# Attention over group-normalised tokens: TensorE's row sums move from behind the fourth score matmul of a slot to directly behind the value products

**Profiler page.** The page is one execution under the profiler, slowest core; times in us unless marked ns, Lnnn a source line. Parts: engine busy times, 40 slices in busy tenths (PEclk is TensorE's granted clock), DMA queues, the critical chain, the costliest instruction groups (busy, mean ns, idle before and its releaser), DMA issues.

```text
span 1885.0 us, 30321 instructions
## 1 busy us (share of the span) xinstructions
PE 1727.9 (92%) x9440; PEld 531.2 (28%) x9440; DVE 1156.5 (61%) x2022; ACT 1257.5 (67%) x2033; POOL 1182.0 (63%) x613
## 2 busy tenths in 40 slices
PE   3799999999998999999999999999989999999993
PEld 1233223323232232322323222332223223222220
DVE  2577767666666666656666656766656666666710
ACT  1247777866677676766868667786666768777781
POOL 3126767755676666666766666675567666767783
PEclk9989999998999999999999999999999999999995
DMA  2404141402414033151402314141151404132102
GB/s 67 73 1 79 30 89 41 91 20 58 86 46 85 27 74 56 48 94 49 80 18 75 67 47 85 41 88 26 53 91 46 85 20 90 23 78 43 58 19 73
DMA packets 74285, 109.28 MB, mean 58 GB/s; under 512 B 26176, under 2 KB 39040, under 8 KB 74112
## 3 DMA queue, kind: packets, MB, share of 16 engines
q1 hardware_dynamic: 74112, 107.13, 26.8%
HBM read 42.99 MB, written 12.98 MB: 30 GB/s over the span
## 4 chain that ended last, share of the span: by engine, by line
PE 71%; DMA 10%; SPq 8%; ACT 4%; issue 4%; DVE 2%; POOL 1%; ACTq 0%; POOLq 0%; DVEq 0%
PE max_ps L453 17%; PE heads_ps L543 16%; PE scores_ps L528 15%; PE sums_ps L558 9%; DMA k_stack<-qk_lo 8%; SPq L358 6%; ACT probs L681 3%; PE extra_ps L516 2%; PE extra_ps L511 2%; PE extra_ps L512 2%; PE extra_ps L513 2%; PE extra_ps L515 2%; DMA inv_rows<-inv_spread 1%; PE extra_ps L475 1%; PE extra_ps L474 1%
## 5 line engine op out<-in xcount | busy, mean ns | idle before, releaser
L825 DVE TENSOR_REDUCE half_max<-max_ps 128x1 f32<-128x512 f32 x1536 | 1012.1, 685 | 524.7 <-PE max_ps L453 489.2
L681 ACT ACTIVATE probs<-scores_ps,exp_scale 128x512 f32<-128x512 f32 x1536 | 995.4, 686 | 442.0 <-PE scores_ps L528 416.7
L751 POOL TENSOR_TENSOR prob_pairs<-probs 128x1024 f32<-128x1024 f32 x384 | 898.2, 2357 | 482.2 <-ACT probs L681 480.0
L528 PE MATMUL scores_ps<-q_stack,k_stack 98*128 98x512 f16 x1536 | 598.5, 391 | 77.5 <-ACT probs L681 61.4
L453 PE MATMUL max_ps<-k_stack,q_stack 96*128 96x512 f16 x1536 | 608.1, 398 | 4.2 <-DMA k_stack<-qk_lo 2.2
L543 PE MATMUL heads_ps<-probs,v_sb 128*32 128x512 f32 x3072 | 416.4, 615 | 0.0
L453 PEld LDWEIGHTS max_ps<-k_stack,q_stack 96*128 96x128 f16 x1536 | 150.5, 98 | 615.6 <-issue 514.9
L558 PE MATMUL sums_ps<-prob_pairs,ones 128*32 128x512 f32 x1536 | 215.3, 634 | 1.7 <-POOL prob_pairs L751 1.7
L528 PEld LDWEIGHTS scores_ps<-q_stack,k_stack 98*128 98x128 f16 x1536 | 151.8, 99 | 219.4 <-ACT probs L681 132.3
L740 POOL TENSOR_TENSOR x_res<-projected,x_res 96x512 f32<-96x512 f32 x64 | 81.1, 1267 | 82.3 <-ACT projected L613 82.3
L868 DVE TENSOR_TENSOR qk_lo<-extra_ps,qk_hi 128x512 f16<-128x512 f32 x96 | 66.0, 688 | 86.9 <-ACT qk_hi L601 84.7
(11 more groups left out here) (92 smaller groups left out, 1018.4 us busy)
## 6 DMA issues: line engine op xcount, KB each, us to landing
q_stack<-qk_hi SPq DMA_DIRECT2D x96, 128.0 KB, 4.4
k_stack<-qk_hi SPq DMA_DIRECT2D x96, 128.0 KB, 5.6
inv_sb<-inv_rows SPq DMA_DIRECT2D x48, 256.0 KB
x_res<-x SPq DMA_DIRECT2D x16, 768.0 KB, 5.4
out<-x_res SPq DMA_DIRECT2D x16, 768.0 KB, 4.8
x_sb<-x SPq DMA_DIRECT2D x16, 512.0 KB, 7.3
x_sb<-x SPq DMA_DIRECT2D x32, 256.0 KB, 8.7
q_stack<-qk_lo SPq DMA_DIRECT2D x48, 128.0 KB, 4.2
```

The costliest lines, as they stand in the source:

```text
L528: pe.matmul(scores_ps[:, u_bank(s, u), :], k_stack[0:SHIFTED, st.parity, h, P * tile:P * (tile + 1)], q_stack[0:SHIFTED, st.parity, h, HAL ...
L681: nc.scalar.activation(probs[:, a, s % RING, HALF * half:HALF * (half + 1)], scores_ps[:, u_bank(s, u), :], ACT.Exp, scale=exp_scale[:, 0: ...
L751: nc.gpsimd.tensor_tensor(prob_pairs[:, a, j % PAIR_RING, :], probs[:, a, (s - 1) % RING, :], probs[:, a, s % RING, :], ALU.add).then_inc( ...
L825: nc.vector.tensor_reduce(half_max[:, a, tile, half:half + 1], max_ps[:, bank, :], AX_X, ALU.max).then_inc(max_read[bank], 1)
```

**Timings so far.**

- median of 3 runs: 1878.63 us (1876.38 to 1881.58)
- the profiled execution: time, span: 1886.8 us, 1885.0 us
- mean granted TensorE clock: 0.96
- busy share PE, ACT, DVE, POOL: 92%, 67%, 61%, 63%
- chain that ended last: PE, DMA, SP's queue, ACT: 71%, 10%, 8%, 4%

**Computes.**

```python
x = x.reshape(B, C, N).transpose(0, 2, 1)          # of the group-normalised x; N = 1024
qkv = jnp.einsum('bnc,oc->bno', xt, qkv_w)
q, k, v = ...                                      # B, 6 heads, N, 32
attn = jnp.einsum('bhnd,bhmd->bhnm', q, k) * SCALE
attn = jax.nn.softmax(attn, axis=-1)
out = jnp.einsum('bhnm,bhmd->bhnd', attn, v)
out = jnp.einsum('bnc,oc->bno', out, proj_w) + proj_b
x = x + out
```

**Patch.** The row sums of a slot (`count`) are issued in unit 1, directly behind the value products (`weigh`), where they were issued in unit 3, behind the fourth score matmul and the second part of an extra. Nothing else is changed: the slots in which they are made, their operands and their waits stay the same.

```diff
-COUNT_UNIT, HEADS_UNIT, SUMS_UNIT = 3, 2, 3
+HEADS_UNIT, SUMS_UNIT = 2, 3
...
                         if u == 1:
                             if s == 0 and st.tail:
                                 weigh(st.b - 1, 1 - st.parity, SLOTS - 1)
                             elif s > 0 and st.attend:
                                 weigh(st.b, st.parity, s - 1)
+                            for j, par, q in st.due(s, PAIR_COUNTED, PAIR):
+                                count(j, q)
                         if u >= 2 and st.extra(s) is not None:
                             fill(st, s, u - 2)
-                        if u == COUNT_UNIT:
-                            for j, par, q in st.due(s, PAIR_COUNTED, PAIR):
-                                count(j, q)
                         if st.maxed(s) is not None:
                             row_max(st, s, u)
```

**Outcome.** The edit cost 0.56% of the run time.

The changed kernel takes 1889.46 us (median of 10 runs, 1880.70 to 1896.25), the kernel before 1878.54 us in the same comparison. The ratio is 1.0056, with a 95% interval of 1.0032 to 1.0080: slower by about 11 us, where no change or a small gain was forecast.

A forecast was written before the change was run, and what follows sets the result against it. TensorE, 92% busy, was taken to set the pace. The slots summed to 0.96 - 0.15 - 0.85, about zero a step; with a possible further 0.04 us a block saved, the forecast was 1874 us, range 1858 to 1897.

The forecast's parts named there:

- The idea that this wait would appear, and its size: TensorE's score matmuls after a slot without the block behind its fourth score matmul: a stall of 0.41 us, read from slot 10.
- The switch saved per block: Each of the 192 blocks of row sums: one switch between wide and narrow matmuls less, 0.17 us saved.
- the 0.09 us for entering the narrow block: Fourth score matmul ahead of the sums: takes 0.31 us against about 0.22 for a full matmul, so entering costs 0.09.
- The three slots with a transpose: Slots of a step with a transpose: it hides part of the stall, estimated net -0.05 us each.
- those with a projection: Five slots of a step with projections: they hide all of the stall, -0.17 us each, 0.85 us saved a step.
- the four bare slots: Slots 1, 9, 15 and 23 of a step: they get the stall, net +0.24 us each, 0.96 a step.
- the forecast's own sum of zero: Whole step: 0.96 - 0.15 - 0.85 us, about zero a step.
- a gain of 0.04 us a block: Switch at each block of sums: it may save a little more, 0.04 us a block, 8 us over 16 steps.
- The path to a loss that the prediction named, seven slots that stall: Sums' loads not hidden, transposes hide nothing: seven slots lose 0.32 us, five gain 0.09, +1.8 a step; chance of slower 0.33.
- the lower of the two times given for it, 1890 and 1907 us: Whole kernel on the path to a loss: about 1890 us with transposes hiding most, about 1907 with them hiding nothing.

**Why the prediction was wrong.**

The main cause: in the slots of a step without a projection the block of row sums, behind the fourth score matmul, gave ScalarE the microsecond that it needs to finish the exponentials for the next slot. With the block moved up, TensorE waits there. Moving the block in those slots alone made the kernel 1.0073 times as long (13.7 us), against 1.0056 (11 us) for the whole change; with exponentials of half the length in both kernels, which leaves 0.06 us of the 0.41 us of that wait in a bare slot, the whole change made it 31 us faster (1868.64 to 1837.76 us).

Point by point:

- **The idea that this wait would appear, and its size: right.** It was read from slot 10, which never had a block there: second score matmul of the next slot 1.74 us behind the third of this one, where six matmuls at 0.22 us take 1.33, so a stall of 0.41. The changed kernel has just these 1.74 us in slot 9.
- **The switch saved per block: about right in a bare slot, too large with a projection.** Forecast 0.17 us. The bare slots went from 3.94 to 4.13 us, +0.19: the stall of 0.41 less 0.22. The slots with projections gained 0.14. There the block had stood behind a 64-row matmul, which in slots 3, 17 and 19 has a gap of 0.32 us behind it whatever follows (the lines below are of slot 4 of the kernel before, where no block follows), so the 0.09 us for entering the narrow block was not to be had. The saving that is left there is that the sums start 0.89 us behind the value products and not 1.00, since their first loads are hidden. The Trainium skill, TensorE: Matmul & The Clock Gate, section "Step-by-step: what each phase is for", says that weight loads are pulled ahead of matmuls in flight where row groups do not conflict or the background buffer is the target; this trace agrees that they are pulled ahead, in slot 9 of image 6 with four loads of the sums at 813.74 us, beside the second half of the value products, and their matmuls from 814.17 on; which of the two conditions holds here it does not tell.

```profile
792.18 0.39 PE L516 MATMUL extra_ps<-xhat_b,w_lo 64*128 64x512 f16 x1
792.50 0.39 PE L453 MATMUL max_ps<-k_stack,q_stack 96*128 96x512 f16 x1
```

- **The three slots with a transpose: wrong sign.** The transpose was to hide most of the stall, for a net -0.05 us. It takes only 0.11 us of TensorE's time, so it hid 0.11 of the 0.41 us: 0.41 - 0.11 - 0.22 = +0.08, and slots 5 and 21 measured +0.08 and +0.07.
- **Slot 4 was missed.** It has no row sums and so was left out of the sum, yet it takes 4.36 us and not 4.13. Slot 3's block had also given ScalarE time for a normalisation (0.80 us) and a copy (0.57) queued behind its exponentials; now slot 4's start later: in image 6 its first exponential starts 1.10 us behind its score matmul and not 0.42, and slot 5's first two score matmuls wait. With short exponentials slot 4 does not change at all.
- **The sum and the step that failed.** With the measured sizes, slot 13 taken like the other two with a transpose, a step is 4 x 0.19 + 3 x 0.07 - 5 x 0.14 + 0.23 = +0.50 us, 8 us over 16 images, where the forecast had about zero. Three terms were mis-sized: the slots with a transpose came to +0.21 us a step and not -0.15, those with a projection to -0.70 and not -0.85, and slot 4, put at nothing, to +0.23; the four bare slots went the other way, +0.76 and not +0.96. And the forecast's own sum of zero is 1878 us. The 1874 were got by laying on it about half of 8 us, a gain of 0.04 us a block that no row showed; that turned "no change" into a gain. The path to a loss that the prediction named, seven slots that stall, was the one that came. The 1889.46 us measured lie close to the lower of the two times given for it, 1890 and 1907 us, but by luck: that sum reckoned 0.32 us for a bare slot, which measured 0.19, and nothing for slot 4.
- **Not every slot counts.** In twelve images ScalarE waits in slot 13 for a transfer. The end of that wait came 30.16 us behind slot 7's second score matmul before and 30.25 after, on average, while TensorE reached slot 13 25.62 and 25.54 us behind it. What slots 7 to 12 gain or lose ends in that wait; what counts lies between slot 13 and the next slot 7. There slots 15, 21, 23, 1 and 5 lose, 17, 19 and 3 gain, and slot 4 loses: +0.58 us a step in the trace where the loop does not turn (68.84 to 69.42).
- **The wait in slot 13 gave something back.** The forecast had no term for it. The block there is now done during the wait and at full clock; behind the wait TensorE needed 9.30 us up to slot 15 and not 10.05, and slots 7 to 15 took 7.9 us less over twelve images. With the block moved in that slot alone these were 9.26 us, and 10.2 us less; its timed runs measured 0.9983 (0.9963 to 1.0003), so the gain is seen in the traces and likely, but not shown, in the time.

What stays open: the passages over a turn of the loop took 1.4 us more each in the changed kernel's trace, of which the slots explain 0.6; with the block moved in slot 13 alone they took 0.6 more as well, with no slot changed there, so this may vary from execution to execution. And moving the block only in the slots with projections measured 1.0024 (1.0005 to 1.0044), 4.5 us slower, although its slots are 0.13 us a passage shorter in total. Its runs had a mean granted clock of 0.9554, against 0.9604 before; time and clock go together from run to run, at 1.26 us for each 0.001 (the kernel before: 1870.7 us at 0.967, 1886.41 us at 0.955), so that much goes with some 6 us, an estimate, and would cover the loss. Why its clock was lower is not shown.

**What to carry to other kernels.**

A block of independent work on the busiest engine can be the cover for another engine's latency. Before moving it, look for a place in the same kernel where the block is missing, read the stall there from start to start, and subtract what the move saves; then go on to the slot behind, where the other engine's queue is still late. What else stands in the slot hides only as much of the stall as it takes of the busiest engine's time. A sum of zero is a forecast of no change, and stretches that end in a fixed transfer wait are left out of it.

**What the runs showed of the hardware.**

- Two blocks of four narrow float32 products in a row took 0.89 us to the second block and 0.97 us from there to the next wide matmul, against 1.00 us for one: merging saves 0.11 to 0.14 us, and another 0.09 us where a wide 98-row matmul had preceded the block.
- Behind the 64-row matmul of 512 columns the next one started 0.32 us later, both a wide one (792.18 to 792.50) and a narrow block (1010.58 to 1010.90, slot 3 of another image), where behind a 98-row one a wide follower started 0.22 us later.
- During TensorE's idle stretch of 4.3 us in slot 13, which ended at 833.00 us, the granted clock fell to 0.50 (the lower of the two levels, 1.2 GHz) and stayed there from 831.7 to 838.5 us; the same block took 1.87 us there against 1.00 us at full clock in slot 9 (1036.34 to 1037.34).
- Wide float16 matmuls of 512 columns, each with its own weight load, followed each other at 0.22 us. The Trainium skill, TensorE: Matmul & The Clock Gate, section "Back-to-back issue gap", gives 216 ns by its formula for an isolated gap and about 131 ns for a sustained stream with loads; the trace agrees with the first and not with the second, and the measurement decides here.
